# Second attention of a two-layer block: VectorE's order, two query products, the weight loads and the normalising of P

## The edit

VectorE's order in a turn changes: both softmax sums, the first split and the first inverse come ahead of the query sums. Of the query products TensorE makes 0, 1, 2 and then 3, 4 in the first turn (0, 1 and 2, 3, 4 before), and in the second turn product 6 ahead of the output products of the second half. Normalising P (times the inverse of the row sum) moves from one GpSimd instruction to four of ScalarE. Both output weights of a pair are loaded and split in its first turn, and then the two query weights; before, one output weight came in each turn. Ahead of the loop, `xs_lows` moves from GpSimd to VectorE, and all but the last two query products come ahead of the first scores. GpSimd writes the remainder of the query weights' combinations (`q_diff_lows`) in two instructions instead of one.

```diff
         def l1_items(i, j):
             if isinstance(i, int) and i >= H // 2 - 2:
-                return [(l1e_c, 0, 2 * (i - (H // 2 - 2)) + j, "o")]
-            return [(l1_c, i, 1, "q0"), (l1_c, i, 2, "q1"), (l1_c, i, 3, "o")] if j else [(l1_c, i, 0, "o")]
+                return [] if j else [(l1e_c, 0, 2 * (i - (H // 2 - 2)) + k) for k in range(2)]
+            return [(l1_c, i, 2 * j + k) for k in range(2)]
...
# SyncE, loads
-                    for chunks, t, k, what in l1_items(i, j):
-                        src = row(l1_o, n) if what == "o" else row(l1_q, 2 * i + (4 if what == "q0" else 5))
-                        load(sp, chunks, t, k, src)
+                    if j == 0:
+                        for k, (chunks, t, c) in enumerate(l1_items(i, 0)):
+                            load(sp, chunks, t, c, row(l1_o, 2 * i + k))
+                        for k, (chunks, t, c) in enumerate(l1_items(i, 1)):
+                            load(sp, chunks, t, c, row(l1_q, 2 * i + 4 + k))
...
# GpSimd
             def q_diff_lows(i):
                 pool.wait_ge(ws_high, i + 1)
-                pool.tensor_tensor(ws[:, 1], wd[:, :, :], ws[:, 0].bitcast(F32), ALU.subtract).then_inc(ws_low, 1)
...
-            def normalised(i, j, f):
-                k = 4 * i + 2 * j + f
-                pool.wait_ge(p1_inv, 2 * k + 2)
-                pool.tensor_tensor(p1[:, f], p1[:, f], over(inv1[:, f], P), ALU.mult).then_inc(p1_norm, 1)
+                for k in (0, 2):
+                    pool.tensor_tensor(ws[:, 1, k:k + 2], wd[:, k:k + 2, :], ws[:, 0, k:k + 2].bitcast(F32), ALU.subtract).then_inc(ws_low, 1)
...
             def pair(i, par):
-                late = isinstance(i, int) and i == H // 2 - 1
-                for j in range(2):
-                    more = not (late and j == 1)
-                    if more:
-                        normalised(i + j, 1 - j, 0)
-                    for chunks, t, k, what in l1_items(i, j):
-                        if what == "q0":
-                            if more:
-                                normalised(i + j, 1 - j, 1)
-                            q_lows(i + 2, par)
-                        if what == "o":
-                            low(pool, chunks, t, k, w_o1[:, par, j, 1, :], w_o1[:, par, j, 0, :])
-                    if len(l1_items(i, j)) == 1:
-                        if more:
-                            normalised(i + j, 1 - j, 1)
-                        if len(l1_items(i, 1)) > 1:
-                            q_diffs(i + 2)
-                    else:
-                        q_diff_lows(i + 2)
+                for k, (chunks, t, c) in enumerate(l1_items(i, 0)):
+                    low(pool, chunks, t, c, w_o1[:, par, k, 1, :], w_o1[:, par, k, 0, :])
+                if l1_items(i, 1):
+                    q_diffs(i + 2)
+                    q_lows(i + 2, par)
+                    q_diff_lows(i + 2)
...
# ScalarE
+            def normalised(i, j, f):
+                k = 4 * i + 2 * j + f
+                act.wait_ge(p1_inv, 2 * k + 2)
+                for b in range(4):
+                    e = act.activation(p1[:, f, b, :], p1[:, f, b, :], ACT.Identity, scale=inv1[:, f, b:b + 1])
+                e.then_inc(p1_norm, 1)
...
+                    def o_highs():
+                        if not start:
+                            act.wait_ge(x1_ready, NB * i)
+                        for k, (chunks, t, c) in enumerate(l1_items(i, 0)):
+                            high(act, chunks, t, c, w_o1[:, par, k, 0, :])
...
                     pt1_evac(0)
-                    if late:
-                        weights()
+                    if late and j == 0:
+                        o_highs()
                     if more:
                         exps(i + j, 1 - j, 0)
                     ot1_evac(0)
                     if not late and j == 0:
                         q_copy(i + 1)
-                    pt1_evac(1)
                     if more:
                         exps(i + j, 1 - j, 1)
+                        normalised(i + j, 1 - j, 0)
+                    pt1_evac(1)
+                    if not late and j == 0:
+                        o_highs()
+                    if j == 1 and l1_items(i, 1):
+                        q_highs(i + 2, par)
+                    if more:
+                        normalised(i + j, 1 - j, 1)
                     ot1_evac(1)
-                    if not late:
-                        weights()
+                    if j == 1 and l1_items(i, 1):
+                        q_diff_highs(i + 2)
...
# VectorE
-                    for f in range(2):
-                        if more:
-                            sums(i + j, 1 - j, f)
-                        if f == 1:
-                            ot1_lo(i, j, 0, par)
-                            if more:
-                                inverse(i + j, 1 - j, 0)
...
-                        if f == 0 and not late:
-                            pair_sums(i + 1, 5 if j else 1)
+                    if more:
+                        sums(i + j, 1 - j, 0)
+                    adds(0)
+                    if more:
+                        sums(i + j, 1 - j, 1)
+                    ot1_lo(i, j, 0, par)
+                    if more:
+                        inverse(i + j, 1 - j, 0)
...
+                    if not late:
+                        for s in (5, 6) if j else (1, 2):
+                            pair_sums(i + 1, s)
                     if more:
                         inverse(i + j, 1 - j, 1)
+                    adds(1)
                     ot1_lo(i, j, 1, par)
-                    if not late:
-                        for s in (6,) if j else (2, 3, 4):
-                            pair_sums(i + 1, s)
+                    if not late and j == 0:
+                        pair_sums(i + 1, 3)
+                        pair_sums(i + 1, 4)
...
# TensorE
-            for s in range(3):
+            for s in range(5):
                 queries(0, 0, s)
             scores(0, 0, 0)
-            for s in range(3, 6):
-                queries(0, 0, s)
+            queries(0, 0, 5)
+            queries(0, 0, 6)
             scores(0, 0, 1)
-            queries(0, 0, 6)
...
                     values(0)
-                    for s in () if late else (5,) if j else (0, 1):
+                    for s in () if late else (5,) if j else (0, 1, 2):
                         queries(i + 1, 1 - par, s)
                     p_transposes(1)
+                    if not late and j == 1:
+                        queries(i + 1, 1 - par, 6)
                     outs(1)
...
                     values(1)
-                    for s in () if late else (6,) if j else (2, 3, 4):
+                    for s in () if late or j else (3, 4):
                         queries(i + 1, 1 - par, s)
```

More of the change, by code:

```diff
@@ L548, in q_weights @@
                 return [(f0_c, 0, F0_Q + 2 * i + j) for j in range(2)]
[L549 to L555, removed]
+            return l1_items(i - 2, 1)
         def groups(eng, body):
@@ L804, in q_diffs @@
                 if not (isinstance(i, int) and i == 0):
-                    pool.wait_ge(ws_low, i)
+                    pool.wait_ge(ws_low, 2 * i)
                 pool.tensor_tensor(wd[:, 0, :], r1[:, lo], r1[:, hi], ALU.add).then_inc(ws_sum, 1)
@@ L838, in _ @@
             q_lows(0, 0)
-            xs_lows(0)
             q_diff_lows(0)
-            for p in range(1, 4):
-                xs_lows(p)
             q_diffs(1)
             q_lows(1, 1)
-            normalised(0, 0, 0)
-            normalised(0, 0, 1)
             q_diff_lows(1)
             def pair(i, par):
-                late = isinstance(i, int) and i == H // 2 - 1
-                for j in range(2):
-                    more = not (late and j == 1)
-                    if more:
-                        normalised(i + j, 1 - j, 0)
-                    for chunks, t, k, what in l1_items(i, j):
-                        if what == "q0":
-                            if more:
-                                normalised(i + j, 1 - j, 1)
-                            q_lows(i + 2, par)
-                        if what == "o":
-                            low(pool, chunks, t, k, w_o1[:, par, j, 1, :], w_o1[:, par, j, 0, :])
-                    if len(l1_items(i, j)) == 1:
-                        if more:
-                            normalised(i + j, 1 - j, 1)
-                        if len(l1_items(i, 1)) > 1:
-                            q_diffs(i + 2)
-                    else:
-                        q_diff_lows(i + 2)
+                for k, (chunks, t, c) in enumerate(l1_items(i, 0)):
[4 more added lines that the diff above has]
+                    q_diff_lows(i + 2)
             pairs(pool, pair)
@@ L1201, in _ @@
             exps(0, 0, 0)
+            normalised(0, 0, 0)
             q_diff_highs(1)
             exps(0, 0, 1)
+            normalised(0, 0, 1)
             def pair(i, par):
@@ L1668, in xb_lows, with xs_lows @@
```

(54 more changed lines are left out.)

## What the kernel has to compute

```python
x = _rmsnorm(hidden_states, ln_weight)
h_q = (x @ w_q.T).reshape(b, lq, H, DH)
h_k = (key_value_states @ w_k.T).reshape(b, lk, H, DH)
h_v = (key_value_states @ w_v.T).reshape(b, lk, H, DH)
score = jnp.einsum('bqhd,bkhd->bhqk', h_q, h_k)
score = score + position_bias[None]
m = attention_mask[:, None]
score = jnp.where(m, score, -jnp.inf)
score = jax.nn.softmax(score, axis=-1)
score = jnp.where(m, score, 0.0)
attn = jnp.einsum('bqhk,bkhd->bqhd', score, h_v).reshape(b, lq, H * DH)
out = attn @ w_out.T
return hidden_states + out
```

## Baseline

| | |
|---|---|
| time, median of 3 runs | 1786.53 us (1785.95 to 1786.82) |
| the profiled execution's own time | 1786.16 us |
| its span in the trace | 1784.4 us |
| busy: TensorE, VectorE, GpSimd, ScalarE | 1673.4, 1296.4, 744.1, 730.1 us |
| chain that ended last | PE 62%, issue 16%, DVE 11%, POOL 7%, DMA 2% |
| first and last start of the normalising of P (L833) | 1042.7 and 1567.4 us |

### One profiled run, no edit

How to read it: one execution, slowest core, us unless ns; L and a number is a source line. 1 busy time by engine, 2 the same in 40 slices (tenths; PEclk the granted TensorE clock), 3 DMA queues, 4 the chain that set the end, 5 groups by cost and what they waited for, 6 DMA issues and landing times.

```text
span 1784.4 us, 27434 instructions
## 1 busy us (share of the span) xinstructions
PE 1673.4 (94%) x8424; PEld 1387.3 (78%) x8424; DVE 1296.4 (73%) x2290; ACT 730.1 (41%) x1864; POOL 744.1 (42%) x591
## 2 busy tenths in 40 slices
PE   7999999999999999999999978898888889889998
PEld 5777888888888888888878767777777777768887
DVE  7769667668878777877844766677677677787675
ACT  4233222424544454544553544444444444443221
POOL 3345444445445544544523535344443434322221
PEclk9999999999999999999999999999999999999999
DMA  4455555451211210210113233232232322313331
GB/s 146 122 167 178 196 199 153 148 152 50 66 42 35 71 48 28 66 59 18 53 54 101 76 102 106 74 116 94 83 116 73 104 87 103 109 49 106 106 106 48
DMA packets 121897, 169.98 MB, mean 95 GB/s; under 512 B 9440, under 2 KB 62944, under 8 KB 121824
## 3 DMA queue, kind: packets, MB, share of 16 engines
q1 hardware_dynamic: 112480, 164.66, 28.4%
q10 hardware_dynamic: 9344, 4.40, 0.9%
HBM read 124.99 MB, written 44.04 MB: 95 GB/s over the span
## 4 chain that ended last, share of the span: by engine, by line
PE 62%; issue 16%; DVE 11%; POOL 7%; DMA 2%; ACT 1%; SPq 1%; POOLq 0%; DVEq 0%; ACTq 0%
PE bank L319 18%; PE bank L321 17%; PE bank L320 17%; PE bank L347 4%; PE bank L1914 3%; POOL p L833 2%; PE bank L2171 2%; DMA raw<-l_q_dram 1%; DVE w_o L311 1%; PE bank L2119 1%; POOL w_o L311 1%; POOL ws L822 1%; POOL wop L444 1%; DVE raw L1343 1%; DVE sm L1720 1%
## 5 line engine op out<-in xcount | busy, mean ns | idle before, releaser
L319 PE MATMUL bank<-w_o,o_t 128*128 128x512 f32 x512 | 212.6, 415 | 16.7 <-POOL w_o L311 15.1
L444 POOL TENSOR_TENSOR wop<-raw,wop 128x1024 fp32r<-128x1024 f32 x60 | 145.7, 2434 | 194.5 <-ACT wop L908 194.5
L321 PE MATMUL bank<-w_o,o_t 128*128 128x512 f32 x512 | 201.2, 393 | 0.0
L320 PE MATMUL bank<-w_o,o_t 128*128 128x512 f32 x512 | 199.7, 390 | 0.0
L833 POOL TENSOR_TENSOR p<-p,inv 128x512 f32<-128x512 f32 x64 | 66.7, 1043 | 266.5 <-DVE inv L1734 266.5
L1161 ACT ACTIVATE p<-sm,nmx 128x128 f32<-128x128 f32 x256 | 99.6, 390 | 155.4 <-DVE nmx L1725 155.4
L758 POOL TENSOR_TENSOR q_sq<-q_raw 128x512 f32<-128x512 f32 x64 | 71.2, 1112 | 166.1 <-ACT q_raw L921 166.1
L319 PEld LDWEIGHTS bank<-w_o,o_t 128*128 128x128 f32 x512 | 96.2, 188 | 37.3 <-issue 18.5
L319 PE MATMUL bank<-wop,cb 128*128 128x512 f32 x280 | 113.9, 407 | 11.2 <-DVE wop L1389 5.7
L908 ACT ACTIVATE wop<-raw 128x1024 fp32r<-128x1024 f32 x62 | 64.7, 1059 | 145.9 <-PE bank L321 140.1
L989 ACT ACTIVATE p_t<-bank 128x512 fp32r<-128x512 f32 x64 | 38.3, 599 | 201.5 <-PE bank L347 201.5
(11 more groups left out here) (259 smaller groups left out, 4754.1 us busy)
## 6 DMA issues: line engine op xcount, KB each, us to landing
v_d<-stg SPq DMA_DIRECT2D x64, 256.0 KB, 2.5
k_d<-stg SPq DMA_DIRECT2D x64, 256.0 KB, 2.1
raw<-l_q_dram SPq DMA_DIRECT2D x64, 256.0 KB, 3.4
raw<-l_o_dram SPq DMA_DIRECT2D x64, 256.0 KB, 3.5
k_t<-k_d SPq DMA_DIRECT2D x32, 512.0 KB, 4.9
v<-v_d SPq DMA_DIRECT2D x32, 512.0 KB, 3.3
raw<-l_k_dram SPq DMA_DIRECT2D x19, 512.0 KB, 4.5
pk<-f_p_dram SPq DMA_DIRECT2D x33, 256.0 KB, 3.7
```

What stands on the lines that cost most here:

```text
L319: pe.matmul(dst, lh, rh, start=(first and k == 0), stop=False)
L320: pe.matmul(dst, lh, rl, start=False, stop=False)
L321: last = pe.matmul(dst, ll, rh, start=False, stop=(final and k == n - 1))
L444: eng.tensor_tensor(wop[:, g % RING, 1], raw_block(W_OPERAND[g % STEPS]), wop[:, g % RING, 0].bitcast(F32), ALU.subtract).then_inc(op_low, 1)
```

## On the chip

Run time went down by 2.9%.

The changed kernel takes 1733.86 us (median of 4 runs, 1733.41 to 1736.76) against 1786.3 us before: a ratio of 0.971, with a 95% interval of 0.9693 to 0.9726. The forecast was 1733 us, between 1720 and 1757.

A forecast was written before the change was run, and what follows sets the result against it. The prediction took TensorE as the limit in the second attention: of 56.5 us of waits 48 go, the stage's start gives about 4 more and its end 1 to 2, so 1786.5 - 53 is 1733 us, between 1720 and 1757.

The forecast's parts named there:

- TensorE's three waits: Second attention, each pair of heads: value, score and output products wait, 45.9 us per 400, about 4 of 34.5; all removed.
- the last query sum: Second attention: with the sixth query product ahead of two output products, its sum is ready about 2.7 us before the scores.
- a wait taken at the length of its idle time: Steady stretch, 1060 to 1555 us: TensorE waits 56.5 of 495 us; 7 to 9 stay, so 48 go.
- the split of the 53 us: Second attention: 48 us from the steady stretch, about 4 from the stage's start, 1 to 2 from its end.
- the normalising as mere load: Second attention: normalising adds at most 100 us to ScalarE, 43% to about 62% busy; halves ready 3 to 7 us early.
- GpSimd's lighter load shortens VectorE's floor step: Second attention: less work on GpSimd should shorten VectorE's 624 ns floor step, an instruction on four elements.
- the named danger: ScalarE's queue: copy behind exponential and normalisation; if VectorE is late, stalls of 5 us a pair, about 1800 us; slower 0.04.

## Looking back

### Why the prediction was right in the time, and which of its terms were not

**The main cause is the order of VectorE's instructions.** In the kernel before, VectorE held the split of the attention output and the second softmax step behind a query sum that had to wait for TensorE, and TensorE's value products then waited for the split. The timeline of the kernel before, one turn:

```profile
1254.68 0.60 ACT L1221 ACTIVATE o_t<-bank 128x512 fp32r<-128x512 f32 x1 [0.54 <-PE bank L2171]
...
1257.53 0.69 DVE L1745 TENSOR_TENSOR q_t<-bank,q_p 128x512 f32<-128x512 f32 x1 [3.96 <-PE bank L321]
1258.14 0.68 DVE L1717 TENSOR_TENSOR sm<-bank,b_sb 128x512 f32<-128x512 f32 x1
...
1260.38 0.68 DVE L1787 TENSOR_TENSOR o_t<-bank,o_t 128x512 fp32r<-128x512 f32 x1
...
1261.21 1.13 PE L2171 MATMUL bank<-p_t,v 128*128 128x128 f32 x8 [0.69 <-DVE o_t L1787]
```

VectorE idled 3.96 us ahead of the query sum (L1745), with a softmax step (from L1717) and the split (L1787) behind it, though ScalarE's copy that the split needs was done at 1255.28. With that order alone changed, the kernel before fell from 1784.6 to 1739.1 us, 45.5 us. The changed kernel with the normalising left on GpSimd takes 1716.2 us, about 23 us less: the earlier query products and output weights, which end the other two waits, and the small rest of the diff, not taken apart further. Normalising on ScalarE then costs 17.7 us, and gives the 1733.9 us of the change. Part of such differences comes from ahead of the stage: TensorE's first transposes of keys, which no edit touches, start at 70.6 to 74.3 us in these four traces. From the first score products to the next layer norm's transposes the three steps are 45.1, 29.7 and 21.1 us: from 555.8 us to 510.7, 481.0 and 502.1.

**Right: TensorE's three waits were the thing to remove.** The value products waited for VectorE's split, the score products for the last query sum, and the output products for GpSimd's weight remainder; the forecast read them as about 4 us of each pair's 34.5, and all three are gone. In one pair of the changed kernel the last query sum ends 2.2 us ahead of the score products that need it, where the forecast had 2.7. ScalarE's copy of the first query product comes once a pair; from its second to its sixteenth it took 481.1 us before and 428.5 after. That is 14 pairs at 34.4 and at 30.6 us, and as much as the whole gain of 52.4.

**Wrong: a wait taken at the length of its idle time.** The forecast summed idle time alone: 56.5 us in the steady stretch, of which 7 to 9 would stay. From 1060 to 1500 us 12.1 us stayed, and more than idle time went. Ten pairs, from the fourth to the fourteenth of those copies, in the kernel before, the changed kernel, and the changed kernel with the normalising on GpSimd (the length in us, then TensorE's busy us and matmuls, then the other engines; TensorE's clock third from the end):

```profile
1118.28:1462.81 344.53, 305.55 (x1702) 254.91 (x1701) 244.05 (x430) 147.51 (x461) 146.69 (x130) 1.00 0.28 95
```

```profile
1111.63:1416.90 305.27, 298.44 (x1702) 256.14 (x1701) 234.09 (x431) 187.88 (x621) 102.93 (x100) 1.00 0.31 108
```

```profile
1108.53:1404.00 295.47, 295.47 (x1702) 256.93 (x1701) 237.14 (x431) 143.56 (x461) 143.89 (x140) 1.00 0.32 111
```

With no wait left, a pair takes 29.5 us. That is 4.9 us less than before, of which 3.9 are idle time and 1.0 is busy time, for the same 1702 matmuls at the same clock. A likely reason, not tested by itself: in these traces matmuls of 0.39 us that follow one another start 0.23 us apart, and a wait breaks that overlap.

**Wrong: the split of the 53 us, and its nearness is luck.** The forecast had 48 from the steady pairs, 4 from the start of the stage and 1 to 2 from its end. The 13 pairs from the third copy on took 447.2 us before and 396.8 after, 50.5 less, 41.2 of it idle and 9.3 busy time. From the first copy to the third 1.0 us was gained, and from the sixteenth to the next layer norm 0.4 lost. At the start, up to 1060 us, the kernel before waited 0.91 + 1.64 + 0.25 + 4.79 = 7.6 us, and the kernel after 0.80 + 0.44 + 4.08 + 3.44 = 8.8 us, now mostly for ScalarE's copies. Above all, without the move of the normalising the change is worth 70 us, and the move costs 17.7: the forecast had neither, and the two cancel to within a microsecond of its 53.

**Wrong: the normalising as mere load.** The forecast gave ScalarE up to 100 us more work and found the normalised half ready 3 to 7 us ahead of its transposes, so it set no cost. The load came (ScalarE is 61% busy, 62 in the forecast), and the halves are in time, 2.8 to 9.4 us ahead in one pair. But the normalising stands in ScalarE's queue ahead of a copy that is not. The forecast did not name that the second half's exponentials cannot start until TensorE's transposes have read the P that they overwrite; that is where ScalarE idled 2.54 us in one turn. With the normalising back on GpSimd, the wait for that copy falls from 8.9 to 0.7 us in 400, and the time by 17.7 us.

**Wrong: that GpSimd's lighter load shortens VectorE's floor step.** This softmax step on four elements did fall, from 624 to 230 ns, but with the normalising back on GpSimd it stayed at 229, though GpSimd was then busy 189.6 us of 400, against 169.4 before. With the weights in the old order it was 460. So the step does not follow GpSimd's load; which of GpSimd's instructions beside it sets its length was not taken further. It is not what most of the gain came from: with VectorE's new order alone the step still took 478 ns, and 45.5 us were gained.

**Right: the named danger.** The forecast named as the strongest way to slower that the copy behind an exponential and a normalisation stalls TensorE if VectorE is late, at about 1800 us. With VectorE's old order put back alone the changed kernel takes 1886.0 us, and the value products wait 41.7 us in 400 for that copy. With GpSimd's normalising as well it takes 1823.3 us. In the change itself VectorE is not late, and the same wait is 8.9 us.

**Waits of before are no prices.** Putting back one part of the change alone cost 152 us (VectorE's order), 84 (the weights) and 37 (the last query product), 273 in all for a change that gained 52. The three waits of before, over 15 pairs, would have priced them at 27, 18 and 14 us. Each part meets the other queues' new order: with the weights put back, the path to the output weight is as long as before (6.1 and 6.2 us), but TensorE reaches it some 2.5 us sooner. And in the other direction VectorE's order alone gave 45.5 us where its wait, 1.8 us a pair, said 27.

### What to carry to other kernels

Where all engines run their instructions in program order, look for the instruction that idles at the head of a queue with ready work behind it, and put that work first; here this alone gave 45.5 of 1785 us. Before moving an operation to an engine with idle time, find what stands behind it in that engine's queue: ScalarE was 43% busy, and the move still cost 17.7 us. Count a short wait of TensorE above its idle time: the waits of a pair were 3.9 us of idle time and cost 4.9. Judge such a change part by part, for one of its parts can cost what another gains.

### What the runs showed of the hardware that was not expected

GpSimd can hold up a VectorE instruction for nearly the whole of one of its own. The timeline of the kernel with VectorE's new order alone:

```profile
1256.25 2.40 POOL L822 TENSOR_TENSOR ws<-wd,ws 128x1024 fp32r<-128x1024 f32 x1
1256.33 2.86 DVE L1720 TENSOR_TENSOR sm<-sm,m 128x512 f32<-128x512 f32 x1
```

VectorE's mask addition took 2.86 us where its median is 0.69: it began 0.08 us after GpSimd's remainder and ended 0.54 us after it. The Trainium skill, "SBUF — State Buffer", section "Who interferes with whom", says that a VectorE instruction with two SBUF inputs contends with a GpSimd instruction that reads SBUF; this addition has both inputs there, and the trace agrees, with 2.86 against 0.69 us. None of TensorE's waits listed for that kernel names a step of this chain.

A wait can cost TensorE more than its length, even beyond the lost overlap. In the kernel with VectorE's old order put back the granted clock from 1100 to 1500 us was 0.88 of full speed, against 1.00 in the changed kernel, and the timeline shows the two levels:

```profile
1243.61 2.07 PE L2113 MATMUL bank<-k_t,q_t 128*128 128x128 f32 x8 [2.58 <-DVE q_t L1755]
...
1246.18 0.78 PE L319 MATMUL bank<-w_o,o_t 128*128 128x512 f32 x1
...
1247.42 0.39 PE L319 MATMUL bank<-w_o,o_t 128*128 128x512 f32 x1
```

After an idle time of 2.58 us the same matmul takes 0.78 us, and then 0.39 again; the granted clock is 0.52 of full speed from 1243.6 to 1247.3 us and 1.00 behind: the 1.2 and 2.4 GHz levels of TensorE's clock. With the weights in the old order, where TensorE idles 3.75 us at a time, it was 0.93 from 1100 to 1500 us. Part of the cost of these runs is this. In ten pairs the kernel with VectorE's old order takes 104.4 us more than the changed kernel, 62.0 of it idle time and 42.4 longer busy time for the same 1702 matmuls; the busy part holds the lower clock and the lost overlap together, and they were not separated.
